# A transformer layer on one core: SyncE's reloads at a row's turn moved later, the last row's loop written out, and VectorE's layer norm put ahead of its feed-forward work

## The chip, the cores and the metric

The kernel runs on one core of one Trainium2 chip. The metric is the device time in microseconds (us) of one execution. Of the kernel before, three runs gave 3357.15 us as median (3356.49 to 3362.36).

## The reference, cut to what matters

One pre-norm transformer layer on x of shape (8, 1024, 256), all in float32: eight rows (batch entries) of 1024 tokens.

```python
x = x + attn(layernorm(x), W_in, b_in, W_out, b_out)    # 16 heads of 64, rotary, causal softmax
x = x + ffn(layernorm(x), w_gate, w_up, w_down)         # 256 -> 704 -> 256

def fp4_linear(x, w):                                   # both operands quantised in blocks of 16
    return einsum('bsk,nk->bsn', fp4_quant_dequant(x), fp4_quant_dequant(w))
ffn(x) = fp4_linear(silu(fp4_linear(x, w_gate)) * fp4_linear(x, w_up), w_down)
```

fp4_quant_dequant finds each block's largest magnitude, divides by it, rounds to the grid 0, 0.5, 1, 1.5, 2, 3, 4, 6, and multiplies back.

## The kernel before, in words

**Steps.** The 16 heads are four groups of four heads. A step is one row b and one group g, so there are 32 steps, numbered here n = 4b + g, and step 3, 7, 11, ... is a row's last one, called a turn. Every operand of a matmul is held as a high and a low part, so most products are three matmuls (L692 to L694).

**Slots.** Each engine's program is written slot by slot. A step has slots 0 to 36, and slots 32 to 36 of one step are slots 0 to 4 of the next, so the code of an iteration begins at slot 5 and ends after slot 4 of the following step. In each slot an engine calls its parts in a fixed order. On VectorE that order is (L1280): `maximum` (the row maximum of the scores of unit u, L1125; one in each slot 0 to 31), `inverse` (L1133), `qkv` (the rotary products, L1091, slots 1, 3, 5, 7 and 17, 19, 21, 23), `y_part` (L1141), `ffn` (L1195, L1202, L1207, L1211), `proj` (adds the attention's output into resid, L1104, slots 25, 29, 33, 36), `ffn_chains` (the feed-forward layer norm and the nine operations of a quantisation, L1046 to L1056) and last `ln`.

**The layer norm of the next row** (`ln`) is done in a turn only. The tokens of row b+1 are loaded into the cos and sin tables (four chunks), once the tables have served their last product of row b. VectorE takes statistics in slots 8 to 11 (L1064 to L1072), normalises in slots 9 to 12 (L1077), TensorE transposes a chunk in each of slots 14 to 17 (L700), ScalarE copies it out (L910, its last part in the slot, behind its `exp`, L949), and VectorE makes the low part (L1082). TensorE's transposes of chunk k wait for VectorE's low part of chunk k-1. Then SyncE loads the tables back (L521), and the first rotary product of row b+1 (slot 17) waits for that.

**The feed-forward part of a row** runs one row later, two tiles of 128 tokens in a step. Each tile has a stream with a buffer xf. Stream 0's tile starts in slot 2, where VectorE waits for its load and takes statistics (L1169). Stream 1's starts in slot 18. Stream 1's last operation is in slot 4 of the next step (L1211). In row 0 the weights are quantised in that place instead. The attention's result of row b goes from resid to a DRAM tensor mid in four quarters (`mid_store`, L562), and the tiles are loaded from there (`ffn_load`, L550).

**SyncE** issues every DMA of the kernel in the order of its program. Its largest item is `place`: 24 DMAs (L545 to L547) that lay half of the rotated q and k into qs, kh and kl; there are four of them in a step. The order in a step is: in a turn, the loads of the next row's tokens; place(p=1, half 0); w_in (L527); place(1, 1); in a turn, the tables; w_v (L530); place(0, 0); w_in; the store of stream 0's tile, waiting for its landing (L555), and its next load; in a turn, mid_store 0, a wait for its landing and stream 0's first load of the new row; place(0, 1); in a turn, mid_store 1 and 2; store and load of stream 1; w_out (L533); in a turn, mid_store 3, a wait for mid_store 1 to 3, and the load of resid with row b+1 (L524).

**Loops.** Row 0 is written out. Rows 1 to 6 are one loop of four steps (L317), whose back edges come five times. Steps 28 to 30 of the last row are a second loop of one step (L321), and step 31 is written out.

Of the kernel before, what the change touches and what calls it, by code (L numbers as in the profile page):

```python
# [34 lines left out]
B, T, D = 8, 1024, 256  # L35
# [3 lines left out]
G = H // GH  # L39
# [119 lines left out]
def seq_program(nc, x, win, wout, bqk, bv, bout, wg, wu, wd, cos, sin, ident, maskb, out):  # L159
    with ExitStack() as ctx:  # L160
# [59 lines left out]
        def settle(eng):  # L220

            eng.nop(nofuse=True)
# [58 lines left out]
        mid_out = [sem(f"mid_out{c}") for c in range(4)]  # L281
# [28 lines left out]
        def loops(eng, one):  # L310

            for g in range(G - 1):
                one(Step(0, g, False, False), Step(0, g + 1, False, False))
            one(Step(0, G - 1, False, True), Step(1, 0, True, False))
            with eng.Fori(1, B - 1) as b:  # L317
                for g in range(G - 1):
                    one(Step(b, g, True, False), Step(b, g + 1, True, False))
                one(Step(b, G - 1, True, True), Step(b + 1, 0, True, False))  # L320
            with eng.Fori(0, G - 1) as g:  # L321
                one(Step(B - 1, g, True, False), Step(B - 1, g + 1, True, False))
            one(Step(B - 1, G - 1, True, True, final=True), None)

# [183 lines left out]
        def _(sp):  # L508
# [9 lines left out]
            def table_load(half):  # L518
                cols = slice(half * TH, (half + 1) * TH)
                for dst, src in zip(tables[half], (cos, sin)):  # L520
                    sp.dma_start(dst, src[:, cols]).then_inc(table_in[half], 16)  # L521

            def resid_load(bn):
                sp.dma_start(resid[:, :, :], x[bass.ds(bn, 1), :, :].rearrange("b (t p) d -> p (b t) d", p=P)).then_inc(resid_in, 16)  # L524
# [34 lines left out]
            def mid_store(s, c):  # L559
                sp.wait_ge(proj_add, 4 * (s.n + 1) + c + 1)  # L560
                settle(sp)
                sp.dma_start(mid[bass.ds(s.b, 1), c * QB:(c + 1) * QB, :].rearrange("b (t p) d -> p (b t) d", p=P),  # L562
                             resid[:, 2 * c:2 * c + 2, :]).then_inc(mid_out[c], 16)
# [53 lines left out]
            def one(s, following):  # L617
                if s.final:
                    final_step(s)
                    return  # L620
                if s.last:
                    for half in range(2):
                        sp.wait_ge(rope_mul, 4 * s.qkv(1) + 2 * half + 2)
                        settle(sp)
                        for k in (2 * half, 2 * half + 1):
                            ln_load((s.b + 1) % B, k)
                place(s.qkv(1), 1, 0)
                sp.wait_ge(qk_mm, 4 * s.qkv(1) + 4)
                settle(sp)
                w_in_load(0, (s.g + 1) % G)  # L630
                place(s.qkv(1), 1, 1)
                if s.last:
                    for half in range(2):
                        sp.wait_ge(ln_tr, LN_CHUNKS * (s.b + 1) + 2 * half + 2)
                        settle(sp)
                        table_load(half)
                if s.weights:
                    fw_start(2 * s.g + 1)
                sp.wait_ge(v_mm, 4 * s.n + 4)
                settle(sp)  # L640
                w_v_load((s.g + 1) % G)
                place(s.qkv(0), 0, 0)
                sp.wait_ge(qk_mm, 4 * s.qkv(0) + 4)
                settle(sp)
                w_in_load(1, (s.g + 1) % G)
                if s.ffn:
                    ffn_store(s.b - 1, 2 * s.g, 0, s.nf)
                    if not s.last:
                        ffn_load(s.b - 1, 2 * s.g + 2, 0)
                if s.last:  # L650
                    mid_store(s, 0)
                    sp.wait_ge(mid_out[0], 16 * (s.b + 1))
                    settle(sp)
                    ffn_load(s.b, 0, 0)
                place(s.qkv(0), 0, 1)
                if s.last:
                    for c in (1, 2):
                        mid_store(s, c)
                if s.ffn:
                    ffn_store(s.b - 1, 2 * s.g + 1, 1, s.nf)  # L660
                    if not s.last:
                        ffn_load(s.b - 1, 2 * s.g + 3, 1)
                if s.last:
                    ffn_load(s.b, 1, 1)
                sp.wait_ge(proj_mm, 4 * (s.n + 1))
                settle(sp)
                w_out_load((s.g + 1) % G)
                if s.weights and not s.last:
                    fw_start(2 * s.g + 2)
                if s.last:  # L670
                    mid_store(s, 3)
                    for c in range(1, 4):
                        sp.wait_ge(mid_out[c], 16 * (s.b + 1))
                    settle(sp)
                    resid_load((s.b + 1) % B)

            loops(sp, one)
            sp.wait_ge(t_out, 16 * NT)
# [361 lines left out]
        def _(dve):  # L1040
# [236 lines left out]
                    if slot in LN_SLOT:  # L1277
                        ln_part(s.b + 1, LN_SLOT.index(slot), ps[:, 7, :])

            steps(dve, (maximum, inverse, qkv, y_part, ffn, proj, ffn_chains, ln))  # L1280


        @block.gpsimd
# [129 lines left out]
```

## Time and profile before

| | |
|---|---|
| median of 3 runs | 3357.15 us (3356.49 to 3362.36) |
| the profiled execution's own time | 3359.43 us |
| its span, first to last instruction | 3357.3 us |
| TensorE (PE) busy | 3038.2 us, 90% |
| VectorE (DVE) busy | 2508.5 us, 75% |
| ScalarE (ACT) busy | 1927.8 us, 57% |
| GpSimd (POOL) busy | 1734.9 us, 52% |
| DMA engines | 100 GB/s on average |

Busy time is time in which the engine works on data. A sequencer (marked q: SPq is SyncE's) that waits or issues is not counted. The idle time before an instruction stands in brackets with what ended it; "issue" there is time in which the engine waited for nothing that the profile shows. Matmuls are pipelined and their ends are modelled.

### The profile page before, as it was taken

How to read it: one execution, taken by the hardware profiler on the slowest of the kernel's cores; microseconds unless marked ns; L12 is line 12 of the kernel's file. 1: busy time of each engine (PE TensorE's matmuls, PEld its weight loads, DVE VectorE, ACT ScalarE, POOL GpSimd, SP SyncE). 2: the span in 40 equal slices, each digit the busy share in tenths (PEclk: the TensorE clock that was granted, in tenths of full speed). 3: DMA queues.
4: the chain of work that ended last, by engine and by line, in shares of the span. 5: the costliest groups of instructions: out<-in, count | busy, mean ns of one | idle time of the engine just before them, and what ended most of it. 6: DMA issues, size and time to landing. Idle time of an engine off the chain costs nothing.

```text
span 3357.3 us, 74259 instructions
## 1 busy us (share of the span) xinstructions
PE 3038.2 (90%) x21796; PEld 2491.1 (74%) x21796; DVE 2508.5 (75%) x5094; ACT 1927.8 (57%) x4735; POOL 1734.9 (52%) x1932
## 2 busy tenths in 40 slices
PE   4999899998999899998999989999899998999976
PEld 3777677877777777776777777777777877777765
DVE  5666778787777867778677777778767787777787
ACT  3666565655666555665665555665555655665531
POOL 4555555564555554555455464555555564555531
PEclk7999899999999999999999999999999999999987
DMA  7434443433333433333433334333343333433300
GB/s 256 107 104 110 112 110 95 103 105 99 104 91 92 127 95 99 97 94 103 120 97 87 99 97 116 100 91 100 99 109 93 104 104 103 107 94 89 83 2 13
DMA packets 218918, 336.53 MB, mean 100 GB/s; under 512 B 55552, under 2 KB 96512, under 8 KB 218496
## 3 DMA queue, kind: packets, MB, share of 16 engines
q1 hardware_dynamic: 218496, 331.58, 36.3%
q8 instruction: 182, 2.98, 0.4%
q14 instruction: 240, 1.97, 0.2%
HBM read 105.92 MB, written 24.12 MB: 39 GB/s over the span
## 4 chain that ended last, share of the span: by engine, by line
PE 44%; DVE 28%; SPq 14%; issue 8%; DMA 4%; ACT 2%; POOL 1%; DVEq 0%; ACTq 0%; POOLq 0%
PE ps L817 8%; PE ps L692 7%; PE ps L800 7%; PE ps L694 6%; PE ps L693 6%; DVE rot L1091 6%; DVE nmax L1125 5%; SPq L547 4%; SPq L546 4%; SPq L545 4%; PE ps L784 4%; PE ps L785 4%; DVE qtmp L1050 2%; DVE qtmp L1054 2%; DVE h L1054 1%
## 5 line engine op out<-in xcount | busy, mean ns | idle before, releaser
L1309 POOL TENSOR_SCALAR arena<-arena,rinv 128x128 f32<-128x128 f32 (+7 forms) x1024 | 798.3, 780 | 1428.9 <-DVE rinv L1133 1428.0
L949 ACT ACTIVATE arena<-ps,nmax 128x128 f32<-128x128 f32 (+7 forms) x1024 | 767.5, 750 | 683.9 <-DVE nmax L1125 676.2
L1125 DVE TENSOR_REDUCE nmax<-ps 128x1 f32<-128x128 f32 (+7 forms) x1024 | 762.8, 746 | 397.7 <-PE ps L787 380.3
L974 ACT COPY arena<-ps 128x512 f32<-128x512 f32 (+3 forms) x1536 | 694.8, 485 | 445.8 <-PE ps L800 305.7
L800 PE MATMUL ps<-identf,arena 128*128 128x128 f32 x4608 | 688.5, 277 | 10.8 <-ACT arena L974 7.1
L784 PE MATMUL ps<-kh,qs 128*128 128x384 f32 (+5 forms) x1536 | 559.5, 365 | 103.0 <-ACT arena L949 60.7
L817 PE MATMUL ps<-arena,v 128*64 128x256 f32 (+1 forms) x5120 | 556.2, 364 | 0.1
L785 PE MATMUL ps<-kl,qs 128*128 128x384 f32 (+5 forms) x1536 | 528.5, 345 | 0.0
L800 PEld LDWEIGHTS ps<-identf,arena 128*128 128x128 f32 x4608 | 501.9, 143 | 13.6 <-POOL arena L1309 8.1
L817 PEld LDWEIGHTS ps<-arena,v 128*64 128x64 f32 x5120 | 346.0, 137 | 188.9 <-issue 34.2
L784 PEld LDWEIGHTS ps<-kh,qs 128*128 128x128 f32 x1536 | 296.0, 193 | 151.5 <-issue 106.3
L1295 POOL TENSOR_TENSOR rot<-rot 128x512 f32<-128x512 f32 x256 | 332.4, 1299 | 24.0 <-DVE rot L1091 24.0
L1300 POOL TENSOR_TENSOR rot<-rot 128x512 fp32r<-128x512 f32 x256 | 332.4, 1299 | 16.0 <-issue 16.0
L785 PEld LDWEIGHTS ps<-kl,qs 128*128 128x128 f32 x1536 | 297.0, 193 | 17.2
L692 PE MATMUL ps<-xT,w_in 128*128 128x512 f32 x512 | 222.0, 434 | 20.9 <-DVE xT L1082 12.5
L787 PE MATMUL ps<-mask_t,identb 128*128 128x128 bf16 x1024 | 237.6, 232 | 0.0
L787 PEld LDWEIGHTS ps<-mask_t,identb 128*128 128x128 bf16 x1024 | 99.1, 97 | 157.7 <-issue 140.4
L1091 DVE SCALAR_TENSOR_TENSOR rot<-ps,bqk_t,sin_t 128x512 f32<-128x512 f32 x256 | 188.8, 737 | 25.4 <-DMA sin_t<-in_sin 15.6
L949 ACT ACTIVATION_READ_ACCUMULATOR arena<-ps,nmax 128x1 f32 x1024 | 206.2, 201 | 0.0
L694 PE MATMUL ps<-xT,w_in 128*128 128x512 f32 x512 | 203.8, 398 | 0.0
L693 PE MATMUL ps<-xT,w_in 128*128 128x512 f32 x512 | 203.7, 398 | 0.0
L1091 DVE SCALAR_TENSOR_TENSOR rot<-ps,bqk_t,cos_t 128x512 f32<-128x512 f32 x256 | 189.4, 740 | 1.0 <-PE ps L694 0.8
(324 smaller groups left out, 5931.4 us busy)
## 6 DMA issues: line engine op xcount, KB each, us to landing
qs<-rot SPq DMA_DIRECT2D x1024, 64.0 KB, 2.0
kh<-rot SPq DMA_DIRECT2D x1024, 64.0 KB, 2.0
kl<-rot SPq DMA_DIRECT2D x1024, 64.0 KB, 2.0
w_in<-win_split SPq DMA_DIRECT2D x63, 512.0 KB, 3.8
w_v<-wv_split SPq DMA_DIRECT2D x32, 512.0 KB, 3.5
w_out<-wout_split SPq DMA_DIRECT2D x32, 512.0 KB, 3.6
resid<-in_x SPq DMA_DIRECT2D x8, 1024.0 KB, 5.7
mid<-resid SPq DMA_DIRECT2D x28, 256.0 KB, 3.4
```

What stands on the lines that cost most here:

```text
L692: pe.matmul(dst, lhs(0), rhs(0), start=first, stop=False)
L693: pe.matmul(dst, lhs(0), rhs(1), start=False, stop=False)
L694: return pe.matmul(dst, lhs(1), rhs(0), start=False, stop=last)
L784: pe.matmul(dst, lhs, kh[:, hh, keys], start=True, stop=False)
L785: mm = pe.matmul(dst, lhs, kl[:, hh, keys], start=False, stop=not last)
L800: mm = pe.transpose(ps[:, 4 + tg % 2, j * P:(j + 1) * P], prob(u, (j0 + j) * P, P), identf[:, :])
L817: mm = pe.matmul(ps[HD * e:HD * (e + 1), 6, q0:QB], v[:, j, (2 * p + e) * HD:(2 * p + e + 1) * HD], pt(PT_SLOT[c] + j, e)[:, q0:QB], start ...
L949: act.activation(prob(u, 0, w).rearrange("p (c k) -> p c k", k=chunk), src, ACT.Exp, bias=nmax[:, u % STATS:u % STATS + 1], scale=1.0, acc ...
L974: act.copy(pt_dst(u, j0, nj), ps[:, 4 + tg % 2, 0:nj * P].rearrange("p (j q) -> p j q", q=P)).then_inc(pt_ok, 1)
L1091: a = dve.scalar_tensor_tensor(out=rot[:, half, dst], in0=bank, scalar=bias, in1=table[:, tok], op0=ALU.add, op1=ALU.mult)
L1125: dve.tensor_reduce(nmax[:, u % STATS:u % STATS + 1], ps[:, b0:b0 + w // chunk, 0:chunk], axis=AX.XY, op=ALU.max, negate=True).then_inc(ma ...
L1309: pool.tensor_scalar(pr, pr, rinv[:, u % STATS:u % STATS + 1], 1.0, ALU.mult, ALU.mult).then_inc(prob_ok, 1)
```

## The change

Three edits. The last row's loop of three steps is written out. In SyncE's program, the load of resid moves from the end of a turn into the first step of the next row, behind place(1, 1) and the wait for the three mid stores moves with it; place(0, 1) of a turn moves ahead of the wait for mid store 0 and of stream 0's first load, and mid_store 1 stands before that load too. In VectorE's order `ln` moves ahead of `ffn`, `proj` and `ffn_chains`.

```diff
-            with eng.Fori(0, G - 1) as g:
+            for g in range(G - 1):
                 one(Step(B - 1, g, True, False), Step(B - 1, g + 1, True, False))
@@ SyncE, behind place(s.qkv(1), 1, 1) @@
+                if s.ffn and s.g == 0:
+                    for c in range(1, 4):
+                        sp.wait_ge(mid_out[c], 16 * s.b)
+                    settle(sp)
+                    resid_load(s.b)
                 if s.weights:
                     fw_start(2 * s.g + 1)
...
                 if s.last:
                     mid_store(s, 0)
+                place(s.qkv(0), 0, 1)
+                if s.last:
+                    mid_store(s, 1)
                     sp.wait_ge(mid_out[0], 16 * (s.b + 1))
                     settle(sp)
                     ffn_load(s.b, 0, 0)
-                place(s.qkv(0), 0, 1)
-                if s.last:
-                    for c in (1, 2):
-                        mid_store(s, c)
+                    mid_store(s, 2)
                 if s.ffn:
                     ffn_store(s.b - 1, 2 * s.g + 1, 1, s.nf)
...
                 if s.last:
                     mid_store(s, 3)
-                    for c in range(1, 4):
-                        sp.wait_ge(mid_out[c], 16 * (s.b + 1))
-                    settle(sp)
-                    resid_load((s.b + 1) % B)
@@ VectorE @@
-            steps(dve, (maximum, inverse, qkv, y_part, ffn, proj, ffn_chains, ln))
+            steps(dve, (maximum, inverse, qkv, y_part, ln, ffn, proj, ffn_chains))
```

## Rows read from the trace of the kernel before

**Rows 1.** The page, the chain that ended last: shares of the span by engine.

```profile
PE 44%; DVE 28%; SPq 14%; issue 8%; DMA 4%; ACT 2%; POOL 1%; DVEq 0%; ACTq 0%; POOLq 0%
```

**Rows 2.** Busy time by stretch: steps 7, 8, 9 and 28, cut at their first maximum.

```profile
core 0: us, PE busy (x) PEld busy (x) DVE busy (x) ACT busy (x) POOL busy (x), PEclk, DMA share, GB/s
707.31:815.49 108.18, 96.16 (x694) 78.54 (x693) 87.50 (x182) 61.15 (x151) 59.95 (x66) 0.98 0.38 104
815.49:918.43 102.94, 94.36 (x678) 77.88 (x677) 72.00 (x149) 59.38 (x147) 51.33 (x58) 0.97 0.40 108
918.43:1014.22 95.79, 91.55 (x678) 75.37 (x677) 73.24 (x150) 58.86 (x147) 51.48 (x58) 1.00 0.36 95
2829.23:2925.47 96.24, 91.53 (x678) 75.36 (x677) 73.47 (x150) 58.85 (x147) 51.36 (x58) 1.00 0.43 115
```

**Rows 3.** Timeline of SyncE around the turn 7 to 8: start, us, instruction.

```profile
811.07 0.38 SPq L562 DMA_DIRECT2D mid<-resid  x1
813.34 0.36 SPq L550 DMA_DIRECT2D xf<-mid  x1
...
830.26 1.09 SPq L562 DMA_DIRECT2D mid<-resid  x2
...
848.35 0.56 SPq L545 DMA_DIRECT2D qs<-rot  x1
```

**Rows 4.** The chain that ended last, same place: start, us, what.

```profile
837.18 4.98 DMA mid<-resid
...
842.90 5.26 issue
...
865.91 3.73 DMA w_in<-win_split
```

**Rows 5.** Waits of the whole span: in total, times, longest.

```profile
PE ps L784 <- DMA kl<-rot: 26.9, 6, 20.2
...
PE ps L692 <- DMA w_in<-win_split: 8.2, 6, 1.8
```

**Rows 6.** Timeline of VectorE, slots 2 to 5 of step 8.

```profile
824.02 0.42 DVE L1169 BATCH_NORM_STATS2 fstats<-xf 128x6 f32<-128x256 f32 x1
...
826.57 0.41 DVE L1207 TENSOR_TENSOR hqT<-ps,hqT 128x256 fp32r<-128x256 f32 x1
...
832.37 0.69 DVE L1104 TENSOR_TENSOR resid<-ps,resid 128x512 f32<-128x512 f32 x1 [2.08 <-PE ps L694]
...
837.03 0.56 DVE L1125 TENSOR_REDUCE nmax<-ps 128x1 f32<-128x384 f32 x1 [2.98 <-issue]
```

**Rows 7.** DMA issues: KB each, median us to landing.

```profile
xf<-mid SPq DMA_DIRECT2D x56, 128.0 KB, 2.0
```

**Rows 8.** Timeline of SyncE at the turn 19 to 20.

```profile
2020.93 0.36 SPq L550 DMA_DIRECT2D xf<-mid  x1
```

**Rows 9.** Timeline of VectorE in slot 2 of step 20.

```profile
2029.48 0.42 DVE L1169 BATCH_NORM_STATS2 fstats<-xf 128x6 f32<-128x256 f32 x1
```

**Rows 10.** Busy time of a stretch of step 8 (columns as in rows 2).

```profile
835.10:838.50 3.40, 3.40 (x18) 3.30 (x17) 1.47 (x4) 1.17 (x4) 0.58 (x1) 0.50 0.43 116
```

**Rows 11.** Timeline of VectorE, slots 14 to 17 of turn 7.

```profile
755.91 0.69 DVE L1082 TENSOR_TENSOR xT<-ps,xT 128x512 fp32r<-128x512 f32 x1 [0.37 <-ACT xT L910]
756.52 1.21 DVE L1125 TENSOR_REDUCE nmax<-ps 128x1 f32<-128x1024 f32 x1
...
769.59 0.75 DVE L1091 SCALAR_TENSOR_TENSOR rot<-ps,bqk_t,sin_t 128x512 f32<-128x512 f32 x1 [2.50 <-DMA sin_t<-in_sin]
```

**Rows 12.** Timeline of ScalarE, slot 15 of turn 7.

```profile
759.29 0.59 ACT L910 CAST xT<-ps 128x512 fp32r<-128x512 f32 x1
```

**Rows 13.** Timeline of VectorE, slots 11 and 14 of turn 3.

```profile
359.25 0.69 DVE L1242 TENSOR_TENSOR wdT<-ps,wdT 128x512 fp32r<-128x512 f32 x1 [1.46 <-ACT wdT L1027]
...
370.64 0.69 DVE L1082 TENSOR_TENSOR xT<-ps,xT 128x512 fp32r<-128x512 f32 x1 [2.65 <-ACT xT L910]
```

**Rows 14.** Timeline of VectorE at the last row's back edge, step 29.

```profile
2944.18 0.56 DVE L1125 TENSOR_REDUCE nmax<-ps 128x1 f32<-128x384 f32 x1 [0.22 <-issue]
```

## The prediction, made blind

> **What bounds the kernel now.** I read the page's chain first: of what ended last, 44% is TensorE, 28% VectorE, but 14% SyncE's queue [rows 1]. SyncE computes nothing, so the places where it is on the chain are what this change can touch. To find them I cut the trace into steps at the first score maximum. An ordinary step takes 95.8 us. A turn takes 108.2 and the step behind it 102.9, while step 28, a first step of a row that no back edge precedes, takes 96.24 [rows 2]. So a turn loses some 12 us and the step behind it some 7, and a steady step has nothing for this change to win.
>
> Then SyncE's timeline around the turn from step 7 to 8 [rows 3]. It is continuous: mid store 0, a wait for it, stream 0's load at 813.34, the 24 DMAs of place(0, 1), mid stores 1 and 2 from 830.26, stream 1's store and load, then mid store 3 and its landing, 4.98 us, resid's load, and the loop's back edge with a gap of 5.26 us [rows 4]. place(1, 0) of step 8 thus starts at 848.35, and w_in, behind it, lands at 869.64 with TensorE waiting [rows 4]. In the sum over the span TensorE waits 8.2 us for w_in, and for kl 26.9 - 20.2 (one wait at the very start) = 6.7 us [rows 5]. These 14.9 us are SyncE's lateness behind the turns as it reaches TensorE.
>
> **The change, part by part.**
>
> *resid's load and its wait, later.* Takes about 5 us from SyncE's path before the back edge. In its new place SyncE has slack: it stands ahead of a wait for the rotary work of slot 21, and resid is first needed in slot 25. I count it at nothing there. If that cover were gone, slot 25 would wait for 1 MB. What it can give back is the 14.9 us; bounds 8 (half goes on being late) and 20 (with the half-speed clock behind each wait). I take -14.9.
>
> *place(0, 1) ahead of stream 0's load.* This is the step that decides. Until now the load is issued at 813.34. It is now issued behind 24 placing DMAs and mid store 1. In numbers: mid store 0 is issued by 811.46, place follows at once instead of behind the load (end 813.70), mid store 1 comes 16.4 us behind place's start and takes 0.7, and then the load: at 828.6, 15.2 us later than before. It lands after 2.0 us [rows 7], at 830.5. VectorE wants it in slot 2 of step 8 at 824.02 [rows 6]. So VectorE now stands for 6.5 us. Everything else of VectorE queues behind: the maximum of slot 3, its rotary products, the low part L1207 at 826.57, without which TensorE can't begin stream 1's last product. ScalarE's and GpSimd's work hangs on the maximum. VectorE is busy without a gap from 824.02 to 830.3, so nothing behind the wait swallows it; the next idle time is 2.08 us for a matmul that itself depends on L1207 [rows 6]. The gap between the load's issue and L1169 is 10.7 us here and 8.55 at the turn 19 to 20 [rows 8, 9], where place also was longer, so that VectorE stands 9.7 us there. Over the six turns out of a row with feed-forward work (7, 11, ..., 27) the same subtraction gives 6.5, 6.5, 7.8, 9.7, 6.1 and 6.2, in all 42.8 us. I add 0.5 each, as mid store 1 (256 KB) now is in flight just ahead of the load: 45.8. Bounds: 30 (2.08 of each is swallowed after all) and 54 (the load takes 1.4 us more each time). At the turn 3 to 4 there is no such product of stream 1, TensorE runs ahead, and a stall of 3.9 us falls nearly all into idle time that VectorE has there: 0.5, bounds 0 and 3.9.
>
> *The clock behind that stall.* TensorE has about 7 us without work in each of the six, and then 5 us in which it sets the pace (stream 1's product, a rotary one and the projection). In the trace TensorE's clock stands at 0.50, the lower level of 1.2 GHz, just after the gap at the back edge [rows 10]; a stretch of 3.4 us at half speed costs up to 1.7 us of its work. I take 1.3 for each of six, 7.8 in all; bounds 0 and 10.2. The Trainium skill, TensorE: Matmul & The Clock Gate, section "What's actually happening", states that a TensorE that has idled returns at the lower clock until it has been busy for a while. By that rule all six stalls would pay in full.
>
> *ln ahead of ffn on VectorE.* Slots 8 to 12 don't move: statistics and normalisation come 2.9 us ahead of one product (L1202), for which TensorE had idle time to spare. Slots 14 to 16 do. There the low part L1082 waits for ScalarE's copy, which comes behind ScalarE's exp of the same slot, which waits for VectorE's maximum. Before, three quantising operations covered that time (wait of 0.37 us only [rows 11]); now VectorE waits first and quantises afterwards. In slot 14 the copy still ends at 755.9, so the three operations of 1.9 us come behind it: +1.9. In slot 15 the copy ends 759.88 - 756.52 = 3.4 us after the maximum's start [rows 11, 12], where VectorE is through with maximum and reciprocal after 1.3: another +2. In slot 16 the exp is short: +0.4 or so. The sum is 4.3, of which the wait for the sine table, 2.50 us in slot 17 [rows 11], swallows 2.5: +1.9 for each of six turns, 11.4 in all. Bounds: 0 (the wait for the table swallows it) and 31: turn 3, which has no quantising in slots 14 to 17, shows waits of 2.65, 2.07, 2.20 and 0.79 us there (the first stands in [rows 13]), 7.7 less 2.5, six times. In turn 3 itself ln now stands before the weights' low part L1242 and covers its wait of 1.46 us [rows 13] and one of 0.97: at most -2.4, of which the table's load leaves 1.3. I take -1.3.
>
> *The last row written out.* In the big loop a back edge costs VectorE 2.98 us [rows 6], but in the last row's loop 0.22 [rows 14]. Steps 28 to 30 are each some 0.4 us over 95.8 (step 28 in [rows 2]): -1.2 in all; bounds 0 and -2. The Trainium skill, Runtime: NRT & Kernel Launch, section "Instruction fetch mechanics", states that a taken branch out of the prefetched window stalls the fetch, which is why writing out pays. The big loop's edges agree, with 2.98 us; the small one's don't.
>
> **The sum** is made on the profiled execution (span 3357.3, own time 3359.43): 45.8 + 0.5 + 7.8 - 14.9 + 11.4 - 1.3 - 1.2 = +48.1 us. The median shown, 3357.15, is 2.3 below that execution's time. The difference is carried to it: 3405 us.
>
> **Rivals.**
> 1. *Faster: the stall is hidden and SyncE's path decides.* SyncE and not VectorE would release step 8's slots 2 to 4. For it: SyncE's 14% of the chain [rows 1], and its unbroken run in [rows 3, 4]. Against it: in slots 2 to 4 no engine waits for SyncE, and the load is waited for by the engine that has no gap there. Price: -14.9 - 1.3 - 1.2, which is 3340 us. It decides if VectorE reaches L1169 more than 6 us later than now.
> 2. *VectorE's reorder costs nothing*, as the wait for the table swallows it and the clock stays up: about +30 to +36, 3387 to 3393.
> 3. *The stall is swallowed in part*, 3 to 4 us a turn, by TensorE's running ahead: +20, 3377.
> 4. *The waits add up*: the layer norm's waits as in turn 3, and the clock's loss in full: +70, 3427.
> 5. *The loop's rule*: both edges of the last row were dear and their cost hidden elsewhere: 5.6 less than the forecast, 3399. The 0.22 us speaks against it. It comes from the page's rule on branches, read for this kernel as 2.98 - 0.22 = 2.8 us at each of two edges.
> 6. *Nothing of it matters*, gains and losses cancel: 3357.
>
> **How the numbers follow.** Forecast 0.52, rival 1 0.08, rival 2 0.14, rival 3 0.09, rival 4 0.09, rival 5 0.03, rival 6 0.05. What a measurement of this kernel can tell from no change is about 0.2%, or 6.7 us. Slower: 0.52 + 0.14 + 0.09 + 0.09 + 0.03 = 0.87; within: 0.05; faster: 0.08. The forecast's own range is 3388 to 3421. To hold 8 in 10 the range takes in rival 2 and the near sides of rivals 3 and 4: 3380 to 3424.
>
> **What would show it.** VectorE's timeline has an idle time of 6 to 10 us before L1169 in slot 2 of steps 8, 12, ..., 28, ended by DMA xf<-mid, which no row of before has. The waits for w_in and kl behind the turns fall to near nothing. First steps of a row take about 106 us (95.8 + 3 for the back edge + 7 to 8), step 28 about 103. In turns L1082 has waits of about 2 us at ACT L910, and L1091 in slot 17 has no wait for the table. Steps 29 and 30 take 95.8. I am wrong if the load's wait is absent, or present with first steps no longer than 103 us, and if turns take 108 us or less.

## The result, and the profile after

| | before | after |
|---|---|---|
| median, beside each other | 3356.82 us (4 runs) | 3410.37 us (4 runs) |
| the profiled execution's own time | 3359.43 us | 3409.8 us |
| its span | 3357.3 us | 3408.0 us |

The changed kernel is slower by 1.60% (ratio 1.016, 95% interval 1.0143 to 1.0177). A second set of runs gave 1.0148 (1.0121 to 1.0174). The forecast was 3405 us.

The page of the changed kernel: span, busy time, and the chain that ended last.

```profile
span 3408.0 us, 73210 instructions
...
PE 3046.4 (89%) x21796; PEld 2499.6 (73%) x21796; DVE 2499.8 (73%) x5094; ACT 1924.3 (56%) x4735; POOL 1727.7 (51%) x1932
...
PE 46%; DVE 29%; SPq 12%; issue 7%; DMA 2%; ACT 2%; POOL 1%; DVEq 0%; ACTq 0%; POOLq 0%
```

SyncE's share of the chain fell from 14% [rows 1] to 12% and DMA's from 4% to 2%. So SyncE holds the chain less, and the loss lies elsewhere. Which edit relieved SyncE these shares don't show: with place(0, 1) moved alone (below) they are 13% and 2%. Line numbers are as before up to L636, in SyncE's program, and one higher behind that program (VectorE's L1169 is now L1170).

Busy time by stretch of the changed kernel, cut as in rows 2: steps 7, 8, 9 and 28.

```profile
core 0: us, PE busy (x) PEld busy (x) DVE busy (x) ACT busy (x) POOL busy (x), PEclk, DMA share, GB/s
707.50:818.79 111.29, 97.60 (x694) 80.08 (x693) 85.58 (x182) 61.13 (x151) 58.83 (x66) 0.95 0.38 103
818.79:925.99 107.20, 94.23 (x678) 77.57 (x677) 72.75 (x150) 58.70 (x147) 51.31 (x58) 0.95 0.38 102
925.99:1021.78 95.79, 91.54 (x678) 75.38 (x677) 73.24 (x150) 58.86 (x147) 51.49 (x58) 1.00 0.36 95
...
2868.21:2976.37 108.16, 95.34 (x678) 79.03 (x677) 73.26 (x149) 58.89 (x147) 51.34 (x58) 0.94 0.38 104
```

Beside [rows 2]: the ordinary step 9 is the same to the hundredth. Step 8 takes 107.20 for 102.94 and step 28 108.16 for 96.24. Step 28 is the plainer of the two, as before it had neither a back edge ahead of it nor a late w_in to give back. There the whole price of the late load shows, +11.9 us.

SyncE's timeline of the changed kernel around the turn 7 to 8 (start, us, instruction):

```profile
813.67 0.39 SPq L562 DMA_DIRECT2D mid<-resid  x1
...
830.35 0.59 SPq L547 DMA_DIRECT2D kl<-rot  x1
...
831.28 0.40 SPq L562 DMA_DIRECT2D mid<-resid  x1
831.91 0.37 SPq L550 DMA_DIRECT2D xf<-mid  x1
832.60 0.38 SPq L562 DMA_DIRECT2D mid<-resid  x1
```

VectorE's timeline of the same kernel, slots 2 to 5 of step 8; what stands in brackets is the idle time before the instruction and what ended it:

```profile
834.11 0.43 DVE L1170 BATCH_NORM_STATS2 fstats<-xf 128x6 f32<-128x256 f32 x1 [6.71 <-DMA xf<-mid]
...
836.67 0.41 DVE L1208 TENSOR_TENSOR hqT<-ps,hqT 128x256 fp32r<-128x256 f32 x1
...
844.67 0.69 DVE L1105 TENSOR_TENSOR resid<-ps,resid 128x512 f32<-128x512 f32 x1 [2.80 <-PE ps L695]
...
849.31 0.56 DVE L1126 TENSOR_REDUCE nmax<-ps 128x1 f32<-128x384 f32 x1 [2.95 <-issue]
```

In [rows 3] the load of stream 0 stood 2.27 us behind mid store 0. Here it stands 18.24 us behind it, after the last of the 24 placing DMAs (830.35) and mid store 1. It is waited for: L1170 stands 6.71 us, where L1169 of [rows 6] had no idle time in front of it. And L1105 comes 10.56 us after L1170, where it came 8.35 after L1169. The stall is thus not only passed on, it grows by 2.2 us on the way. The reason is TensorE's clock. Busy time by stretch of the changed kernel, the end of the stall and what follows it (columns as above):

```profile
832.00:835.30 3.30, 0.00 (x0) 0.00 (x0) 1.05 (x5) 0.00 (x0) 0.00 (x0) 0.50 0.60 199
835.30:842.10 6.80, 4.87 (x21) 4.71 (x22) 5.08 (x13) 2.54 (x8) 3.99 (x5) 0.50 0.00 1
```

TensorE had nothing to do in the first stretch, the granted clock stood at 0.50 (1.2 GHz), and it stayed there for the 6.8 us of the second, in which it makes stream 1's last product and the ones that L1105 waits for. The Trainium skill, TensorE: Matmul & The Clock Gate, section "What's actually happening", states that the lower clock is the default state and activity lifts it; these two rows and the 2.2 us agree.

The waits of the changed kernel over the whole span (in total, times, longest):

```profile
DVE fstats L1170 <- DMA xf<-mid: 47.1, 7, 8.4
...
DVE xT L1083 <- ACT xT L911: 33.3, 22, 2.7
...
PE ps L785 <- DMA kl<-rot: 20.1, 1, 20.1
...
PE ps L693 <- DMA w_in<-win_split: 1.4, 1, 1.4
```

Seven stalls make 47.1 us: 6.71, 6.69, 6.73, 7.24, 7.58 and 8.42 in the six places of the forecast, in all 43.4, and 3.76 at the turn 3 to 4. The late transfers of [rows 5] are gone: of kl only the start's 20.1 is left, and of w_in's six waits one, of 1.4 us, which is the start's as well.

**Where the 50.7 us of span are.** The two profiled executions, step by step, beside the terms of the forecast:

| term | forecast | traces |
|---|---|---|
| the stall in six first steps | +45.8 | +43.4 |
| the stall at the turn 3 to 4 | +0.5 | +3.7 |
| half-speed clock behind the six stalls (L1170 to L1105) | +7.8 | +11.3 |
| late w_in and kl (slots 16 to 23 of the five first steps) | -14.9 | -14.8 |
| ln ahead of ffn, six turns | +11.4 | +8.4 |
| ln ahead of ffn, turn 3 | -1.3 | -3.0 |
| the last row written out (steps 29, 30) | -1.2 (three steps) | -2.2 |
| the rest of the span | 0 | +4.0 |
| sum (the terms are rounded) | +48.1 | +50.7 |

Of the rest, 1.7 lies in the other parts of the six first steps, and +2.0, +0.8 and -0.5 in step 31 with the tail, in the ordinary steps and in steps 0 to 2.

VectorE's timeline of the changed kernel, slots 14 to 17 of turn 7, beside [rows 11]:

```profile
756.14 0.69 DVE L1083 TENSOR_TENSOR xT<-ps,xT 128x512 fp32r<-128x512 f32 x1 [2.23 <-ACT xT L911]
...
761.13 0.69 DVE L1083 TENSOR_TENSOR xT<-ps,xT 128x512 fp32r<-128x512 f32 x1 [1.68 <-ACT xT L911]
...
764.94 0.69 DVE L1083 TENSOR_TENSOR xT<-ps,xT 128x512 fp32r<-128x512 f32 x1 [0.55 <-ACT xT L911]
...
770.92 0.75 DVE L1092 SCALAR_TENSOR_TENSOR rot<-ps,bqk_t,sin_t 128x512 f32<-128x512 f32 x1 [1.49 <-DMA sin_t<-in_sin]
```

The waits of the forecast are there (2.23 for 0.37, then 1.68 and 0.55 for none), and the wait for the table has shrunk by 1.0 us here (2.50 to 1.49). Summed, slots 14 to 17 hardly moved: 19.1 to 20.2 us in turn 7, 19.4 to 18.3 in turn 11, and 0.8 us less over all six turns. What the turns lost they lost in slots 18 and 19. These took 2.96 and 5.60 us in five of six turns before, and 3.92 to 4.48 and 5.96 to 6.74 after: 9.4 us more over the six. Slots 8 to 13 add 1.6, and slots 24 and 25 give back 1.8, which makes the 8.4 of the table. The same stretch, 6.8 us long, of both kernels: first after,

```profile
770.40:777.20 6.80, 4.14 (x14) 3.48 (x14) 3.77 (x9) 2.54 (x6) 0.37 (x1) 0.51 0.31 114
```

and before:

```profile
770.40:777.20 6.80, 5.47 (x44) 4.06 (x46) 4.70 (x12) 1.87 (x6) 2.21 (x4) 1.00 0.28 102
```

The granted clock is 0.51 for 1.00, and only 14 matmuls are through instead of 44 (the stretches aren't quite the same work, as the kernels are over 1 us apart by then). The stretches at half speed that begin between 400 us and step 31 add up to 129.7 us after and 68.3 before.

### The profile page after: what moved, and what is told of

It reads as the page before. It is cut to its first block, busy times and chain, and to the rows that moved or that the text cites. A ratio compares the mean times of both kernels' runs of the same rounds, so it can differ in the third digit from the quotient of the medians.

```text
span 3408.0 us, 73210 instructions
## 1 busy us (share of the span) xinstructions
PE 3046.4 (89%) x21796; PEld 2499.6 (73%) x21796; DVE 2499.8 (73%) x5094; ACT 1924.3 (56%) x4735; POOL 1727.7 (51%) x1932
## 4 chain that ended last, share of the span: by engine, by line
PE 46%; DVE 29%; SPq 12%; issue 7%; DMA 2%; ACT 2%; POOL 1%; DVEq 0%; ACTq 0%; POOLq 0%
PE ps L818 8%; PE ps L693 8%; PE ps L801 7%; PE ps L695 7%; PE ps L694 7%; DVE rot L1092 6%; DVE nmax L1126 5%; PE ps L785 4%; PE ps L786 4%; SPq L545 4%; SPq L547 4%; SPq L546 4%; DVE qtmp L1051 2%; DVE qtmp L1055 2%; DVE qtmp L1050 1%
## 5 line engine op out<-in xcount | busy, mean ns | idle before, releaser
L693 PE MATMUL ps<-xT,w_in 128*128 128x512 f32 x512 | 224.8, 439 | 16.3 <-DVE xT L1083 14.8
```

The costliest lines, as they stand in the source:

```text
L693: pe.matmul(dst, lhs(0), rhs(0), start=first, stop=False)
```

## The experiments

Each kernel was timed beside the kernel before on the same chip; ratios are to that, with the 95% interval. The traces show that the load is late. Open were how much each part costs by itself, whether the price follows the stall's length, and what the layer norm's order is worth.

### The load back ahead of place(0, 1), all else as changed

```diff
                     mid_store(s, 0)
-                place(s.qkv(0), 0, 1)
-                if s.last:
-                    mid_store(s, 1)
                     sp.wait_ge(mid_out[0], 16 * (s.b + 1))
                     settle(sp)
                     ffn_load(s.b, 0, 0)
-                    mid_store(s, 2)
+                place(s.qkv(0), 0, 1)
+                if s.last:
+                    for c in (1, 2):
+                        mid_store(s, c)
```

> The changed kernel with one part undone: stream 0's first load of a row is again issued ahead of place(0, 1). The load of resid in the next step, the written-out last row and the layer norm ahead of feed-forward work all stay. Theory (the stall is the load behind 24 placing DMAs): VectorE has no wait for xf ahead of L1170 in slot 2, first steps of a row come to 99 us (95.8 and 3 for the back edge), the half-speed stretches in slot 2 to 4 go, and the kernel takes 3345 to 3352 us. Rival (resid's load or the reorder is what costs): still over 3370 us.

Measured: 3341.46 us, ratio 0.9969 (0.9957 to 0.9981). VectorE's timeline of this kernel in step 8:

```profile
820.10 0.42 DVE L1170 BATCH_NORM_STATS2 fstats<-xf 128x6 f32<-128x256 f32 x1
...
828.46 0.69 DVE L1105 TENSOR_TENSOR resid<-ps,resid 128x512 f32<-128x512 f32 x1 [2.08 <-PE ps L695]
```

No stall, and 8.36 us from L1170 to L1105. Its step 8 by the view of busy time by stretch:

```profile
811.57:909.87 98.30, 91.62 (x678) 75.50 (x677) 72.58 (x149) 58.98 (x147) 51.34 (x58) 1.00 0.42 115
```

It takes 98.30 us at full clock, 8.9 less than in the changed kernel. (Expected were 3345 to 3352 us; it is a little faster.) So place(0, 1) ahead of the load is the whole loss, and what is left of the change is a small gain: the two together make 1.0148 / 0.9969, or +1.8%.

### place(0, 1) ahead of the load, alone

The kernel before with only that order in SyncE's program (mid_store 1 also ahead of the load, mid_store 2 behind it).

> The kernel before with one part of the change alone: in a turn place(0, 1) and mid store 1 stand ahead of the wait for mid store 0 and stream 0's first load. Resid's load and its wait stay at the turn's end. Theory (stall 6.2 to 8.4 us a turn, clock about 2 us more, and SyncE's lateness behind the turns falls away because the engines now are later than SyncE): +35 to +45 us, 3392 to 3402 us, with waits for w_in near nothing although resid's load was not moved. Rival (SyncE's lateness was cured by moving resid's load, and stays without it): +50 to +60 us, and the waits for w_in stay.

Measured: 3410.03 us, ratio 1.0168 (1.0152 to 1.0183). Its waits over the whole span:

```profile
DVE fstats L1169 <- DMA xf<-mid: 45.2, 7, 8.5
...
PE ps L784 <- DMA kl<-rot: 20.1, 1, 20.1
...
PE ps L692 <- DMA w_in<-win_split: 1.8, 1, 1.8
```

The late w_in and kl of [rows 5] vanish here too, though resid's load is where it was. While VectorE stands, SyncE catches up. Expected were 35 to 45 us more than before; it is 1.68%, some 56 us. By quarters of a step (cut at every eighth maximum), the six first steps lose 58.4 us in the first quarter, of which 42.4 are stalls and 13.9 the longer way from L1169 to L1104. The five behind a back edge gain 14.8 in the third, where the late transfers were. But they lose 5.5 in the second, with 24.0 to 27.2 us in four of five for 23.6 to 24.6. In the same four GpSimd's gap at the back edge is 3.9 to 5.1 us, in the fifth 2.6. The kernel with ln last, below, differs from this one in resid's load and the last row alone: its second quarters are 8.5 us shorter in all, and its ratio is 1.0138 for 1.0168. So beside a late load resid's move seems still worth some 0.3% (the two intervals overlap), but not by the late w_in, which the stall alone removes.

### ln ahead of ffn, alone

```diff
-            steps(dve, (maximum, inverse, qkv, y_part, ffn, proj, ffn_chains, ln))
+            steps(dve, (maximum, inverse, qkv, y_part, ln, ffn, proj, ffn_chains))
```

> The kernel before with VectorE's order alone changed: ln ahead of ffn, proj and ffn_chains. Theory (L1082 waits for ScalarE's copy, the wait for the sine table swallows most): turns out of rows 1 to 6 longer by 1 to 2 us each, turn 3 shorter by 3, in all +3 to +9 us. Rival (the reorder is free, all differences of the turns are the clock's phase): turns within 0.5 us, -3 in all from turn 3.

Measured: 3367.78 us, ratio 1.0049 (1.0036 to 1.0063). Its waits over the whole span:

```profile
DVE xT L1082 <- ACT xT L910: 34.7, 22, 2.7
...
DVE rot L1091 <- DMA sin_t<-in_sin: 2.1, 4, 1.0
```

The kernel before had 15.6 us in six waits in the place of the second line. So one wait was swapped for another: 25.1 more at L1082 (9.6 before), 13.5 less at L1091. Expected were 3 to 9 us more; the ratio makes it 16. In this trace the six turns take 107.7 to 109.5 us, 1.1 us more than before in sum, and the span is 1.9 us shorter than before's. Its timed runs are 8 to 14 us longer than the profiled one (3365.5 to 3371.5 against 3357.36), so this trace doesn't show what they lost. That stays open.

### resid's load moved and the last row written out, alone

```diff
-            with eng.Fori(0, G - 1) as g:
+            for g in range(G - 1):
...
+                if s.ffn and s.g == 0:
+                    for c in range(1, 4):
+                        sp.wait_ge(mid_out[c], 16 * s.b)
+                    settle(sp)
+                    resid_load(s.b)
...
                     mid_store(s, 3)
-                    for c in range(1, 4):
-                        sp.wait_ge(mid_out[c], 16 * (s.b + 1))
-                    settle(sp)
-                    resid_load((s.b + 1) % B)
```

> The kernel before with the load of resid and its wait moved into the next row's first step, and the last row written out (which that move needs, as it asks for a step's number). Theory (SyncE's lateness behind the turns is what held TensorE for w_in and kl): waits for w_in and kl behind turns fall from 14.9 us to under 3, first steps of rows 2 to 6 about 99 us, in all -14 to -19 us: 3338 to 3343. Rival (SyncE stays late because place(1, 0) comes behind mid store 3 and the back edge anyway): -1 to -6 us.

Measured: 3340.81 us, ratio 0.9965 (0.9953 to 0.9977). The five first steps behind a back edge take 98.4 to 99.6 us, 17.0 less in all. Step 8 of this kernel by the view of busy time by stretch:

```profile
811.85:910.52 98.67, 91.88 (x678) 75.39 (x677) 72.61 (x149) 58.93 (x147) 51.40 (x58) 1.00 0.42 115
```

The granted clock is 1.00 there, for 0.97 in [rows 2]. SyncE's gap at the back edge is 3.8 to 4.7 us for 4.8 to 5.3, and in the changed kernel 2.7 to 3.8. The turns take 2.6 us less in sum and still wait for the table. This is the good part of the change, some 12 us where 14 to 19 were expected, and it is the same size as in the kernel with the load put back (0.9969), which has the layer norm's new order as well.

### The last row written out, alone

> The kernel before with the last row's loop written out and nothing else. Theory (its back edges cost 0.2 to 0.3 us, measured in the trace): steps 28 to 30 come to 95.8 to 96.0 us, in all -1 us, not to be told from no change. Rival (the written-out row is worth more, as all its steps' numbers are constants): -4 us or more.

Measured: 3356.38 us over 12 runs, ratio 0.9992 (0.9978 to 1.0006). Not told apart from no change. Its steps 28 to 30 take 97.37, 96.04 and 95.71 us, where the first holds a stretch at half speed that costs 1.5 us. The small loop's back edges in the kernel before left gaps of 0.2 to 0.3 us (the first is [rows 14]), so there was little to win.

### The load behind 15, and behind 21, of the 24 placing DMAs

The changed kernel with the load inside place(0, 1), and mid_store 1 and 2 behind it:

```diff
+                    def first_load():
+                        sp.wait_ge(mid_out[0], 16 * (s.b + 1))
+                        settle(sp)
+                        ffn_load(s.b, 0, 0)
+                    place(s.qkv(0), 0, 1, 15, first_load)    # the other kernel: 21
```

> The changed kernel, with stream 0's first load issued behind 15 of the 24 DMAs of place(0, 1) instead of behind all. The load comes 9 x 0.63 + 0.7 = 6.4 us earlier than in the changed kernel. Theory (VectorE stands for exactly as long as the load is late): stalls of 6.7, 6.7, 6.7, 7.2, 7.6, 8.4 us become 0.3, 0.3, 0.3, 0.8, 1.2, 2.0, no half-speed clock in slots 2 to 4, and the kernel takes 3342 to 3350 us. Rival (the load's lateness is only half of it, place ahead of it has a cost of its own): 3360 us or more.

> The changed kernel, with stream 0's first load issued behind 21 of the 24 DMAs of place(0, 1): 3 x 0.63 + 0.7 = 2.6 us earlier than in the changed kernel. Theory (stall by lateness, clock loss by TensorE's gap): stalls of about 4.1, 4.1, 4.1, 4.6, 5.0, 5.8 us; if the clock's loss behind them stays (L1105 then still 10.3 us after L1170 where 8.35 is undisturbed) the kernel takes 3385 to 3392 us; if it goes with the shorter gap, 3372 to 3380 us.

Measured: behind 15, 3357.0 us over 10 runs, ratio 0.9993 (0.9975 to 1.0011); behind 21, 3397.7 us, ratio 1.0107 (1.0085 to 1.0129). VectorE's timeline of the first in step 8 (lines of VectorE are 8 higher than before in these two):

```profile
823.97 0.43 DVE L1177 BATCH_NORM_STATS2 fstats<-xf 128x6 f32<-128x256 f32 x1 [1.24 <-DMA xf<-mid]
...
832.34 0.69 DVE L1112 TENSOR_TENSOR resid<-ps,resid 128x512 f32<-128x512 f32 x1 [2.07 <-PE ps L702]
```

and of the second:

```profile
829.04 0.43 DVE L1177 BATCH_NORM_STATS2 fstats<-xf 128x6 f32<-128x256 f32 x1 [5.78 <-DMA xf<-mid]
...
839.55 0.69 DVE L1112 TENSOR_TENSOR resid<-ps,resid 128x512 f32<-128x512 f32 x1 [2.74 <-PE ps L702]
```

Set in a row (stalls of the six places; the distance from the statistics to the output's addition; the six first steps in sum; the ratio):

| load behind | stalls, us | distance, us | first steps, us | ratio |
|---|---|---|---|---|
| 0 DMAs | none | 8.36 | 590.9 | 0.9969 |
| 15 | 1.14 to 2.13, in all 8.6 | 8.36 | 600.6 | 0.9993 |
| 21 | 4.69 to 5.92, in all 31.9 | 10.4 to 10.9 | 646.8 | 1.0107 |
| 24 and mid store 1 | 6.69 to 8.42, in all 43.4 | 9.7 to 10.7 | 648.6 | 1.0160 |

The place of the load in the queue sets the time, and the mechanism is confirmed. The times were expected lower: 3342 to 3350 us behind 15, and 3385 to 3392 behind 21. Behind 15 the stalls were to be 0.3 to 2.0 us, 4.9 in all. The load took 2.5 to 3.2 us to land there, for 1.9 to 2.0 with the load put back, and that is most of the difference. The placing DMA just ahead of it took 2.6 to 3.7 us there, for 2.0 elsewhere. Behind 21 the load took 2.0 to 2.2, so it isn't the number of placing DMAs ahead that does it; the cause stays open.

The stall passes through in full: behind 15, the first quarters grow by 9.3 us for 8.6 us of stall. The clock's part doesn't grow in proportion. It was absent in all six stalls of 1.1 to 2.1 us, and 2.1 to 2.5 us each in all six of 4.7 to 5.9. Behind 21, the stalls and the distance make 45.7 of the 55.9 us that the first steps grew, and their last quarters 7.6 more: all six take 24.9 to 25.1 us, where 23.48 is the full-clock length. In the changed kernel three of the six do, behind 15 three, with the load put back one. The kernels of the last two lines have 11.5 us between their stalls and only 1.8 between their first steps. Of what lies between, the last quarters make 4.9, the distance 2.7, and VectorE's longer gaps at the back edges 2.1. (The trace behind 21 is of the slowest of its four runs, 3401.16 us.) What decides that quarter's clock stays open.

### ln split: statistics and normalisation ahead, low parts last

```diff
                         ln_stats(s.b + 1, LN_STAT.index(slot))
+
+            def ln_low(s, slot):
+                if s.turn:
                     if slot in LN_SLOT:
...
-            steps(dve, (maximum, inverse, qkv, y_part, ffn, proj, ffn_chains, ln))
+            steps(dve, (maximum, inverse, qkv, y_part, ln, ffn, proj, ffn_chains, ln_low))
```

> The kernel before with VectorE's statistics and normalisation (slots 8 to 12) ahead of its feed-forward work, while the low parts (slots 14 to 17) stay last. Theory (what the reorder costs arises in slots 14 to 17, where L1082 waits for ScalarE's copy): turns out of rows 1 to 6 as before within 0.5 us, turn 3 shorter by 1 to 3, in all -3 to 0 us. Rival (it arises in slots 10 to 13, where the product L1202 now comes behind normalisation): +5 us or more, as in the whole reorder.

Measured: 3355.46 us over 12 runs, ratio 0.9989 (0.9975 to 1.0002), where the whole reorder had 1.0049 (1.0036 to 1.0063). The half in slots 8 to 12 costs nothing. What the reorder costs on the kernel before comes from the low parts of slots 14 to 17, as far as the two ratios can be set side by side: they were measured on different chips.

### The changed kernel with ln last, and the changed kernel once more

> The changed kernel with VectorE's order as it was before (ln last); SyncE's edits and the written-out last row stay. It shows what the reorder costs inside the changed kernel. Theory by the prediction (10 us in sum): ratio to before 1.013, 10 us under the changed kernel. Rival by the first group of runs (with the load back in its place, the reorder made 0.6 us): within 3 us of the changed kernel. Turns should be about 1.5 us shorter and turn 3 about 3 us longer than in the changed kernel.

> The changed kernel once more, beside the others of this group on the same chip, as chips differ by some us: ratio to before 1.016 as in its first measurement (1.0143 to 1.0177).

Measured: with ln last 3407.44 us, ratio 1.0138 (1.0113 to 1.0163); the changed kernel again 3408.56 us, ratio 1.0148 (1.0121 to 1.0174). Inside the changed kernel the order of ln is worth 1.1 us, which these intervals don't tell from nothing. In the two traces the six turns make 651.5 and 655.0 us and turn 3 104.67 and 102.97: +3.5 and -1.7. The other pair that differs in this order alone (resid's load moved, the last row out, without and with ln ahead) says the same in its medians, 3340.81 and 3341.46. Expected from the prediction were 10 us less with ln last; the rival's value, within 3 us, is what came. In the turns of the second pair of traces too, ln ahead has slots 18 and 19 longer (by 6.6 us in six turns) and slots 24 and 25 shorter (by 4.5).

### A faster version: the load early, the table's load moved up

What the runs point to: keep resid's new place, the load of stream 0 ahead of place(0, 1), ln last wherever there is feed-forward work beside it and ahead of it in turn 3 alone. And take away the wait of 2.50 us in slot 17 [rows 11] at its source: the tables' first half is loaded behind 18 of the 24 DMAs of place(1, 1), not behind all.

```diff
+                def tables_back(half):
+                    sp.wait_ge(ln_tr, LN_CHUNKS * (s.b + 1) + 2 * half + 2)
+                    settle(sp)
+                    table_load(half)
                 if s.last:
-                    for half in range(2):
-                        sp.wait_ge(ln_tr, LN_CHUNKS * (s.b + 1) + 2 * half + 2)
-                        settle(sp)
-                        table_load(half)
+                    place(s.qkv(1), 1, 1, 18, lambda: tables_back(0))
+                    tables_back(1)
...
-            steps(dve, (maximum, inverse, qkv, y_part, ffn, proj, ffn_chains, ln))
+            steps(dve, (maximum, inverse, qkv, y_part, ln_early, ffn, proj, ffn_chains, ln))
```

> A candidate: resid's load in the next row's first step, the last row written out, stream 0's load ahead of place(0, 1) as before, ln last except in turn 3, and in a turn the first half of the tables loaded behind 18 of the 24 DMAs of place(1, 1). Theory (in turns the rotary product of slot 17 waits 2.0 to 2.7 us for SyncE to come to the tables): that wait goes to under 0.5 us, turns out of rows 1 to 6 about 2 us shorter, turn 3 3 us shorter, so 10 to 15 us less than the kernel with resid's load moved alone: ratio to before 0.992 to 0.994. Rival (behind the table another wait ends at the same time, TensorE's at ScalarE's copy): turns shorter by under 0.5 us, ratio 0.996.

Measured: 3315.64 us, ratio 0.9867 (0.9843 to 0.9891). VectorE's timeline of this kernel in slot 17 of turn 7, where the product with the table follows the maximum at once:

```profile
767.04 0.42 DVE L1134 TENSOR_REDUCE nmax<-ps 128x1 f32<-128x256 f32 x1
767.38 0.15 DVE L1142 RECIPROCAL rinv<-rsum 128x1 f32<-128x1 f32 x1
767.45 0.73 DVE L1100 SCALAR_TENSOR_TENSOR rot<-ps,bqk_t,cos_t 128x512 f32<-128x512 f32 x1
768.10 0.74 DVE L1100 SCALAR_TENSOR_TENSOR rot<-ps,bqk_t,sin_t 128x512 f32<-128x512 f32 x1
```

Its turn 7 and step 8, by the view of busy time by stretch:

```profile
702.26:806.52 104.26, 94.66 (x694) 77.14 (x693) 87.51 (x181) 60.93 (x151) 59.93 (x66) 1.00 0.40 107
806.52:906.68 100.16, 94.14 (x678) 77.92 (x677) 72.55 (x149) 59.41 (x147) 51.32 (x58) 0.97 0.43 114
```

All six turns take 104.2 to 104.3 us, where before they took 106.8 to 110.0 (turn 7 in [rows 2]). In sum the six turns take 21.5 us less than with only resid's load moved and the last row out: 14.1 of it lies in slots 14 to 17, with the wait, and 7.3 in slots 24 and 25, where a stretch at half speed that cost 1.5 us in five of the six turns is gone. Expected was a ratio of 0.992 to 0.994, from the wait alone; this second part was not in it. Step 8 is 1.9 us longer than in the kernel with the load put back (98.30), and the clock 0.97 for 1.00: here all five first steps behind a back edge have the long last quarter, 24.8 to 25.0 us.

### The same with every row written out

```diff
-            with eng.Fori(1, B - 1) as b:
+            for b in range(1, B - 1):
```

> The same candidate with all rows written out, so that no engine has a back edge. Theory (each of the five back edges costs 2.8 us on VectorE, and the half-speed clock behind it hides): first steps of rows 2 to 6 come to 95.8 us, 14 us less than with the loop: ratio 0.988 to 0.990. Rival (straight code of seven times the length is fetched in time no better): no change from the loop, or slower.

Measured: 3302.74 us (3300.38 to 3305.53; the version above ran at 3313.16 to 3317.77), ratio 0.9827 (0.9803 to 0.9851). VectorE's timeline of this kernel in step 8, around the place of the back edge:

```profile
828.63 0.29 DVE L1061 TENSOR_SCALAR qtmp<-qtmp 128x256 f32<-128x256 f32 x1
828.84 0.55 DVE L1134 TENSOR_REDUCE nmax<-ps 128x1 f32<-128x384 f32 x1
```

The maximum of slot 5 follows without a gap, where [rows 6] has 2.98 us. By the medians five back edges are worth 12.9 us, 2.6 each (14 in all were expected). The Trainium skill, Runtime: NRT & Kernel Launch, section "Instruction fetch mechanics", states that a taken branch out of the prefetched window stalls the fetch and that this is a reason to unroll in full. The big loop agrees, with 2.6 us an edge. The last row's loop, at 0.2 to 0.3 us, has a body a quarter as long; whether its target lay inside the window no run here shows. In the traces the six first steps take 16.2 us less (580.1 for 596.3), of which the turns and the rest give some back (spans 3302.6 and 3311.3). Two of the six turns, 11 and 19, have the stretch at half speed in slots 24 and 25 again (105.7 and 106.2 us for 104.1). This is the fastest version run, 1.7% below the kernel before.

## Why the forecast held, and which of its steps didn't

The likeliest case came about: slower, by the stall of VectorE at the load that was put behind 24 DMAs on a queue that issues in order. By the steps of the forecast:

- **The stall, right in mechanism and nearly in size.** Taking the load's new issue from the lengths in SyncE's timeline, and VectorE's need of it from its own, gave 6.5 us in step 8; it was 6.71. The sum was 43.4 for 45.8. The subtraction alone gave 42.8. That the sums are so near is in part luck. By place the forecast was 7.0, 7.0, 8.3, 10.2, 6.6 and 6.7 us, and measured were 6.71, 6.69, 6.73, 7.24, 7.58 and 8.42: errors of up to 3.0 us that cancel. Of the 0.5 us added at each place for mid store 1 in flight about half was there: the load landed after 2.1 to 2.4 us for 2.0 [rows 7]. No part of a stall was swallowed, as was argued from [rows 6]: the dose of 15 DMAs shows it, at 9.3 us of first quarters for 8.6 of stalls.
- **The turn 3 to 4, wrong.** "A stall of 3.9 us falls nearly all into idle time" priced it at 0.5. The stall was 3.76 and the step lost 3.7: L1105 came after 7.18 us for 8.95, so only 1.8 of the stall was swallowed, and 1.5 us of half-speed clock in the step's last quarter (25.05 us for 23.49) took most of that back. This last is not in every execution: in the second trace of the changed kernel the quarter takes 23.49 and the step 95.27. In all five traces with a stall there (2.0 to 3.8 us) the distance was 7.2 us, so the idle time takes up 1.8 us of a stall and no more.
- **The clock, mis-sized.** The distance from L1170 to L1105 grew by 11.3 us in six stalls, 1.9 each, against 1.3 each in the forecast, just outside its bound of 10.2. The value came from a stretch of 3.4 us at half speed [rows 10]; the stretch behind the stall is 6.8 us long. Rival 4 named this loss in full and was nearer in this term, not in the sum.
- **Late w_in and kl, right in size, half right in cause.** The third quarters gave back 14.8, and the waits are gone. The size has luck in it: the 8.2 us for w_in hold a wait of 1.75 us at the start of the kernel, which wasn't taken out as it was for kl, so the waits behind turns were 13.2 us and not 14.9. And the stall alone gives back 14.8 there. What resid's move adds beside the stall lies in the second quarters. Without the stall, the move and the last row made the kernel 0.35% faster, some 12 us, for 16 in the forecast.
- **ln ahead of ffn, over-sized.** Its steps came as told: waits of about 2 us at L1083, a shorter wait for the table. (4.3 less 2.5 is 1.8 and not 1.9, which is 0.6 us over six turns.) But 11.4 was the price of slots 14 to 17, and there the sum fell by 0.8 us, since the wait for the table gave back up to all of its 2.5 us. What the traces show, 3.5 to 8.4 us in six turns, lies mostly in slots 18 and 19 at half clock, where the forecast had looked for nothing. Turn 3 gave back 3.0 in this trace and 1.7 in the other, for 1.3 in the forecast. The term's net was +10.1 in the forecast, +5.4 in the trace, and 0.7 and 1.1 in the medians of the two pairs. So rival 2, that the reorder costs nothing, holds for the changed kernel by its number. Its second reason, that the clock stays up, doesn't: 0.95 for 0.98 in turn 7. It would have put the forecast at 3393 at most; the clock's larger price, the turn 3 to 4 and 4 us spread over the span made up for it, so the total is nearer than its terms, by luck. On the kernel before, the reorder alone cost 0.49% in timed runs, which the profiled one doesn't show; the cause is open.
- **The last row written out:** -1.2 in the forecast, -2.2 in the trace, 0.9992 with an interval across 1 in the runs. The forecast took each of steps 28 to 30 for some 0.4 us over 95.8, but step 30 took 97.73 before, with a stretch at half speed that costs 1.5 us. All four traces with the last row's loop have such a stretch in step 29 or 30, and one of the ten with the row written out. So these edges may cost more than their 0.2 to 0.3 us, by the clock. Rival 5, 5.6 us more for two edges, is still too large for the traces, in which steps 29 and 30 take 2.2 us less; the interval of the runs alone would not exclude it.
- **What was to be seen.** The idle time of 6 to 10 us was there. First steps took 106.7 to 109.3 us, told as 106. Step 28 took 108.2, told as 103: there the forecast had added 7 us of stall and left out the clock, and the last stall was the longest, 8.42 us for 6.2 + 0.5. "L1091 has no wait for the table" held in some turns and not in turn 7 (1.49).

Rival 1, that SyncE and not VectorE releases step 8, fell with the first stall. Its sum, 3340 us for a hidden load, is near the 3341.46 us of the kernel with the load back, but the kernel before was faster beside that one: the gain was 0.31%, some 10 us, for the rival's 17.4.

## What to carry to other kernels

Before a load is moved behind other DMAs on an in-order queue, subtract: its new issue from the issue lengths of what now stands ahead, plus its landing, against the moment its first reader comes, place by place in the trace. What is left over was paid in full here, and where it leaves TensorE without work, the clock can add to it, as it did behind the longer stalls and not behind the shorter. The same reading finds the gains: a wait for a transfer that was issued behind 24 others (the table's, 2.5 us in each turn) went away when it was issued six DMAs earlier, and with it, in most turns, the stretch of half speed that followed. The landing is a term to leave room for: the same load took 1.9 to 3.2 us by its place in the queue.

## What the runs showed of the hardware

- The clock's loss behind a stall in slot 2 of a first step was either absent (stalls of 1.14 to 2.13 us, six of six) or about 2 us (stalls of 4.69 to 8.46 us, thirty of thirty in five traces, 1.3 to 2.8 each). Among the thirty it did not follow the stall's length.
- The gap at a back edge differs by engine and by what is in flight. SyncE's was 4.8 to 5.3 us in the kernel before and 2.7 to 3.8 in the changed one, in which the load of resid (1 MB) had moved away from it. VectorE's was 2.75 to 3.3 and 2.8 to 4.1. The loop whose body is one step had 0.2 to 0.3 on VectorE.
- The same 128 KB load landed after 1.9 to 2.1 us when issued ahead of the placing DMAs, 2.5 to 3.2 behind 15 of them, 2.0 to 2.2 behind 21, and 2.0 to 2.4 behind all and a store of 256 KB. Why 15 is the slowest place no run shows.
- Small shifts of order move stretches of half speed to places that have no long wait. With ln ahead, the six turns run at a mean granted clock of 0.961 to 0.971 (six traces), with ln or its low parts last at 0.974 to 0.989 (six traces), and at 1.00 and 0.992 in the two kernels with the table's load moved up. Single turns vary more: 0.95 to 1.00 within the kernel before. The last quarter of a first step mostly takes either 23.5 us or 24.8 to 25.1.
